# Attention with a feed-forward block: the softmax maxima move from SBUF into the first columns of the scores' PSUM bank

### What does this kernel compute?

```python
q = (_layernorm(x) @ Wq + bq).reshape(N, L, H, D)          # k, v from ctx_1024
energy = jnp.einsum('nqhd,nkhd->nhqk', q, k)
energy = jnp.where(mask == 0, -1e20, energy)
attn = jax.nn.softmax(energy / np.sqrt(D), axis=3)
out = jnp.einsum('nhqk,nkhd->nqhd', attn, v).reshape(N, L, E)
x = x + out @ Wo + bo
x = x + relu(_layernorm(x) @ W1 + b1) @ W2 + b2
```

### What does the change do?

The two small SBUF tiles `minus_max` and `max_rest` are given up. Both names become views of the first PSUM bank of `scores0`: columns 0 to 15 and 16 to 31 of head 0, whose plain scores the maximum of the first half has read by then. The maximum of the second half writes the same bank as that of the first, and now waits for its end. The four operations of the split are the same; each now reads PSUM, and one writes it.

```diff
-        minus_max, max_rest = sb("minus_max", [P, HEADS]), sb("max_rest", [P, HEADS])
...
+        minus_max, max_rest = scores[0][:, 0, 0:HEADS], scores[0][:, 0, HEADS:2 * HEADS]
...
                     for half in range(2):
                         alone(dve, dve_passed, scores_mm, st.count("B", 2 * GB, 2 * j + half + 1))
+                        if half == 1:
+                            alone(dve, dve_passed, max_done, st.count("B", 2 * GB, 2 * j + 1))
                         nc.vector.tensor_reduce(minus_max[:, half * 8:half * 8 + 8], scores[half][:, :, :], axis=AX.X,
                                                 op=ALU.max, negate=True).then_inc(max_done, 1)
...
-                    nc.vector.tensor_copy(max_parts[:, 0, :], minus_max[:, :]).then_inc(max_split, 1)
+                    nc.vector.tensor_copy(max_parts[:, 0, :], minus_max).then_inc(max_split, 1)
                     dve.wait_ge(max_split, st.count("B", 4 * GB, 4 * j + 1))
-                    nc.vector.tensor_tensor(max_rest[:, :], minus_max[:, :], max_parts[:, 0, :], ALU.subtract).then_inc(max_split, 1)
+                    nc.vector.tensor_tensor(max_rest, minus_max, max_parts[:, 0, :], ALU.subtract).then_inc(max_split, 1)
                     dve.wait_ge(max_split, st.count("B", 4 * GB, 4 * j + 2))
-                    nc.vector.tensor_copy(max_parts[:, 1, :], max_rest[:, :]).then_inc(max_split, 1)
+                    nc.vector.tensor_copy(max_parts[:, 1, :], max_rest).then_inc(max_split, 1)
                     dve.wait_ge(max_split, st.count("B", 4 * GB, 4 * j + 3))
-                    nc.vector.tensor_tensor(max_parts[:, 2, :], max_rest[:, :], max_parts[:, 1, :], ALU.subtract).then_inc(max_split, 1)
+                    nc.vector.tensor_tensor(max_parts[:, 2, :], max_rest, max_parts[:, 1, :], ALU.subtract).then_inc(max_split, 1)
```

### Where does the old version spend its time?

How to read it: one execution, slowest core, us unless ns; L and a number is a source line. 1 busy time by engine, 2 the same in 40 slices (tenths; PEclk the granted TensorE clock), 3 DMA queues, 4 the chain that set the end, 5 groups by cost and what they waited for, 6 DMA issues and landing times.

```text
span 898.8 us, 27292 instructions
## 1 busy us (share of the span) xinstructions
PE 817.1 (91%) x9024; PEld 766.9 (85%) x9024; DVE 781.8 (87%) x1358; ACT 461.5 (51%) x839; POOL 503.6 (56%) x490
## 2 busy tenths in 40 slices
PE   4577999999999999999999999999999999999886
PEld 3467998889888888988888899888889988889886
DVE  6856999999999999999999999999999999998663
ACT  4233555565545556554555555456555544655442
POOL 5444576655556666555666655566565556655230
PEclk9677999999999999999999999999999999999999
DMA  7443444443334444334444433344443334434110
GB/s 244 132 132 97 139 137 127 138 145 110 116 123 135 125 136 145 111 117 120 135 125 136 147 113 115 118 135 125 136 148 114 115 117 134 125 107 121 48 49 24
DMA packets 106494, 110.41 MB, mean 123 GB/s; under 512 B 13664, under 2 KB 93408, under 8 KB 106208
## 3 DMA queue, kind: packets, MB, share of 16 engines
q1 hardware_dynamic: 103200, 109.23, 40.6%
q10 hardware_dynamic: 3264, 0.79, 0.4%
HBM read 32.91 MB, written 8.39 MB: 46 GB/s over the span
## 4 chain that ended last, share of the span: by engine, by line
PE 70%; DVE 14%; issue 6%; ACT 3%; DMA 1%; POOL 1%; DVEq 1%; ACTq 0%; POOLq 0%; SPq 0%
PE bank_A L693 23%; PE bank_B L693 16%; PE scores L707 12%; PE bank_C L693 10%; DVE hid_lo L570 6%; PE attn_ps L744 5%; DVE minus_max L550 4%; PE bank_C L754 2%; PE bank_A L754 1%; ACT hid L434 1%; DVE max_parts L555 1%; ACT hid_hi L441 1%; DMA q_rows<-max_rows 1%; PE attn_ps L725 1%; DMA denom<-attn_raw 1%
## 5 line engine op out<-in xcount | busy, mean ns | idle before, releaser
L419 ACT ACTIVATE probs<-scores 128x1024 f32<-128x1024 f32 x128 | 127.2, 1021 | 122.6 <-PE scores L707 122.6
L550 DVE TENSOR_REDUCE minus_max<-scores 128x8 f32<-128x1024 f32 x128 | 150.4, 1215 | 17.0 <-PE scores L707 16.2
L693 PE MATMUL bank_A<-w_hi,hid_lo 128*128 128x256 f32 x512 | 150.5, 294 | 8.8 <-DVE hid_lo L570 8.7
L570 DVE TENSOR_TENSOR hid_lo<-hid,hid_hi 128x512 fp32r<-128x512 f32 x128 | 143.4, 1155 | 9.2 <-ACT hid_hi L441 9.1
L693 PE MATMUL bank_A<-w_lo,hid_hi 128*128 128x256 f32 x512 | 143.0, 279 | 0.0
L693 PE MATMUL bank_A<-w_hi,hid_hi 128*128 128x256 f32 x512 | 142.9, 279 | 0.0
L337 POOL TENSOR_TENSOR q_rest<-q_rest,q_parts 128x512 f32<-128x512 f32 x32 | 37.4, 1170 | 185.1 <-ACT q_parts L460 185.1
L608 DVE RECIPROCAL denom<-denom 128x256 f32<-128x256 f32 x64 | 111.0, 1737 | 3.7 <-DMA denom<-attn_raw 3.7
L693 PEld LDWEIGHTS bank_A<-w_hi,hid_lo 128*128 128x128 f32 x512 | 96.1, 188 | 14.5 <-ACT hid L434 10.9
L693 PEld LDWEIGHTS bank_A<-w_lo,hid_hi 128*128 128x128 f32 x512 | 96.4, 188 | 0.0
L693 PEld LDWEIGHTS bank_A<-w_hi,hid_hi 128*128 128x128 f32 x512 | 96.0, 188 | 0.0
(11 more groups left out here) (115 smaller groups left out, 2550.5 us busy)
## 6 DMA issues: line engine op xcount, KB each, us to landing
q_rows<-q_parts SPq DMA_DIRECT2D x192, 128.0 KB, 2.4
k_rows<-k_parts SPq DMA_DIRECT2D x192, 128.0 KB
x_in<-in_x SPq DMA_DIRECT2D x32, 256.0 KB, 2.7
ctx_in<-in_ctx_t SPq DMA_DIRECT2D x32, 256.0 KB, 2.9
x_res<-in_x SPq DMA_DIRECT2D x32, 256.0 KB, 2.7
numer<-attn_raw SPq DMA_DIRECT2D x32, 256.0 KB, 2.4
denom<-attn_raw SPq DMA_DIRECT2D x32, 256.0 KB, 2.4
out<-x_bias SPq DMA_DIRECT2D x32, 256.0 KB, 2.2
```

The source lines that it names most:

```text
L419: nc.scalar.activation(probs[:, half * 8:half * 8 + 8, :], scores[half][:, :, :], ACT.Exp, scale=SCORE_SCALE).then_inc(probs_done, 1)
L550: nc.vector.tensor_reduce(minus_max[:, half * 8:half * 8 + 8], scores[half][:, :, :], axis=AX.X, op=ALU.max, negate=True).then_inc(max_don ...
L570: nc.vector.tensor_tensor(hid_lo[:, 2 * i:2 * i + 2, :], hid[i % 3][:, :, :], hid_hi[:, 2 * i:2 * i + 2, :].bitcast(fp32), ALU.subtract).t ...
L693: ins = nc.tensor.matmul(out_ap, lhs(a, k), rhs(b, k), start=first and n == 0, stop=last and n == len(runs) - 1)
```

### What were the times without the change?

| | before |
|---|---|
| time, median of 3 runs | 896.32 us (895.53 to 897.21) |
| profiled execution | 900.64 us, span 898.8 us |
| TensorE (PE) matmuls busy | 817.1 us (91%) |
| VectorE (DVE) busy | 781.8 us (87%) |
| GpSimd (POOL) busy | 503.6 us (56%) |
| ScalarE (ACT) busy | 461.5 us (51%) |
| chain that ended last: PE, DVE | 70%, 14% of the span |

### What was predicted before the run?

It took PE as nearly full, with two waits set by DVE in each 26 us step. A 5 us gain from POOL's gap against 4 us lost at entry 0 gave about 1 us gained: 895 us, range 885 to 909.

### Did it help?

The changed kernel takes 900.04 us (median of 20 runs, 895.23 to 903.12) against 895.93 us of the kernel before beside it (20 runs, 894.38 to 901.26). A second series on another occasion gave 902.36 against 897.58 us, ratio 1.0052 (1.0029 to 1.0075). So the change makes the kernel slower by 0.4 to 0.5%.

What follows compares the result with a forecast made beforehand.

Steps and rivals of the forecast that it cites:

- the two waits of the small operations: First cast (0.84 us) and last subtraction (0.51 us) wait for POOL at SBUF; PSUM sources give back about 0.6 and 0.3 us.
- PSUM accesses: In the split of the maxima: the four small operations together pay an estimated 0.25 us for accessing PSUM.
- The new wait: In the maxima of entry 1: the second maximum waits for the first, adding 0.35 us.
- it must wait for the end of `attn_hi`: After the split, `hid_lo` still takes turns with POOL and waits for `attn_hi`, so only POOL's own gain gets through.
- coming too late for the gap between `attn_hi` and `attn_lo`: `hid_lo` misses the 0.18 us turn; each step waits some 0.7 us longer, 22 us in all, near 918 us.
- POOL's gap before `attn_hi`: On POOL: the gap of 0.35 us should close to 0.18, gaining 0.17 us a step, 5 us over about 31 steps.
- The maxima of entry 0: They end 0.2 to 0.3 us later, of which 0.1 to 0.15 us reaches the query projection: 4 us lost.

### Why the prediction of 895 us was wrong

The forecast was a gain of about 1 us, and a loss of 4 us was measured, inside the range but on the other side of the kernel before.

**What takes the time.** DVE and POOL take turns at SBUF: of two overlapping operations one waits until the other has ended. Behind the maxima of entry 1 the change moved one DVE operation, `hid_lo` (a rest of the hidden layer), from behind a POOL operation, `attn_hi` (the high part of the attention output), to 0.06 us ahead of it in the first step of each pair (the loop body holds two) and level with it within 0.01 us in the second. Where DVE goes first, `attn_hi` takes 1.10 to 1.18 us instead of 0.62, POOL's row ends 0.4 us later, and DVE waits 0.71 us for POOL's `n_rstd`, the scale of the layer norm. Its own row is then late when it comes to the maxima of entry 0 and to `xnT_lo`, for which the query projection on PE waits. In one execution of the changed kernel, second steps in which POOL lost the turn took 26.71 to 26.77 us, those in which it kept it 26.21 to 26.23 us: 0.5 us for 0.01 us of lead. PE waited for `hid_lo` in both, 0.80 to 0.90 us; the difference lay at entry 0, where it waited 0.36 to 0.42 us for the split and 0.23 to 0.26 us for `xnT_lo`, against 0.14 to 0.16 us for `xnT_lo` alone. Delaying `hid_lo` by under 0.1 us, with two useless subtractions in front of it, brought the mean step from 26.40 us in a trace of the changed kernel on the same chip to 26.21 us and the time from 902.36 to 896.87 us, level with 897.58 us for the kernel before.

**Right: the two waits of the small operations were turns, and PSUM frees them.** The forecast read the ends of the cast and the last subtraction, which fell on the ends of POOL's operations, as a wait for POOL. With PSUM sources the cast takes 175 ns (mean 597 before) and the subtraction 174 ns (316). The Trainium skill, page "SBUF — State Buffer", section "Who interferes with whom", says the same: a DVE instruction with two SBUF inputs contends with a GpSimd instruction that reads SBUF, one in a two-port mode, which a cast can enter, contends with GpSimd too, and one with at most one SBUF input outside those modes does not. The traces agree, with the 175 and 174 ns above.

**Wrong size: PSUM accesses were priced at 0.25 us for the four operations.** They cost 9 ns at most, in the one that also writes PSUM: 175, 183, 174 and 174 ns with PSUM, and 174 to 176 ns for undisturbed ones in SBUF. The new wait was priced at 0.35 us and costs 0.26 us (2.60 us for the two maxima instead of 2.34). So the split of entry 1 ended 0.74 us earlier and not 0.3. The Trainium skill, page "VectorE: DVE Perf Modes", section on the TRN2 errata, gives a PSUM source a fixed part of 120 cycles against 58 for SBUF; no run here shows such a difference at 16 elements.

**The step that failed: "it must wait for the end of `attn_hi`".** The forecast had `hid_lo` asked for near 4.15 us after the start of the maxima, behind the start of `attn_hi` at 3.83 us. It came at 3.77 us. The forecast knew the turns and named one way to lose by them, coming too late for the gap between `attn_hi` and `attn_lo`. It did not ask what happens if DVE comes first, though the arrival and the start of `attn_hi` were only 0.3 us apart in its own sum. Coming too late is real too, but it was priced at twice its cost, 0.7 us a step and 918 us in all: with `hid_lo` made to wait for the end of `attn_hi` by a semaphore, DVE came 0.33 us after that end, POOL had already gone on after 0.18 us, the mean step was 26.51 us against 26.17 before, and the kernel took 906.81 us.

**A gain that did not come: POOL's gap before `attn_hi`.** The forecast had POOL's gap of 0.35 us close to 0.18 once the cast is out of the way, 5 us in its sum. It is still 0.35 us with the cast gone from the turn, so this term was nothing. What holds the gap open was not looked for.

**The maxima of entry 0.** They were to end 0.2 to 0.3 us later, 4 us in the sum. The new wait alone, with both tiles left in SBUF, cost 2.1 us (898.54 against 896.46). In the changed kernel they came to lie behind a late row. From their start to the end of the split they took 3.75 us instead of 3.99 where the cast had met a POOL operation before (0.24 us shorter), and 3.75 instead of 3.58 where it had not (0.17 us longer). The longer ones fall on the second step of a pair, which has no slack (it ends 7.75 to 7.83 us after `xnT_lo` in every trace): there DVE idles 0.45 us before these maxima, in both kernels, at the end of the loop body. A DVE row that ends 0.6 us later at the query projection lengthens the second step by all of it (26.78 instead of 26.16 us), while 0.25 us later in the first step costs 0.12 us (26.30 instead of 26.18).

**The parts add up.** The wait between the maxima alone, in the kernel before, costs 0.33% (0.14 to 0.51). The PSUM place for the rest alone gains 0.29% (0.12 to 0.47). All of the change with `hid_lo` a little later, so that the turn is kept in second steps, is level with the kernel before (0.9992, 0.9972 to 1.0012). The turn makes the difference from there to 1.0052. `minus_max` alone in PSUM was not run, so these parts are not a full account. In the first pair of traces the steps account for 7.4 us over 20 steps and the time for 4.1 us; the profiled execution of the changed kernel was the slowest of its twenty, and what share of the steps keeps the turn in the others was not measured.

### What carries over to other kernels?

When two engines exclude each other on an operation, a shorter operation does not simply save its time: work out when the next operations of both engines now arrive, and in which order they go. If an arrival moves across that of the other engine, price both orders, and ask which engine has slack behind it. A part of a change that shortens the path but keeps the order (here only `max_rest` in PSUM: 894.25 against 896.46 us) can be worth more than the whole.

### What did the runs show of the hardware?

- The turn between DVE and POOL went by arrival within about 0.01 us: `hid_lo` 0.01 us after `attn_hi` waited for it (0.62 us for `attn_hi`), level with it or earlier it went first (1.10 to 1.18 us). Within one execution both orders occurred.
- With a DVE fill of 128x256 float32 in SBUF right ahead of it, `hid_lo` went first although its record starts 0.08 to 0.15 us after that of `attn_hi` (1.18 to 1.26 us). Behind a subtraction with a PSUM source, 0.01 us later was enough to lose the turn to POOL. Whether the fill itself held the turn was not tried.
- A semaphore from POOL's operation released the next DVE operation, which waits on two semaphores, 0.33 us after its end, and POOL's own next one after 0.18 us.
- Small DVE operations that do not wait for each other overlap: two added subtractions of 16 elements started 0.10 us apart, where each takes 0.17 us alone and one in a chain of semaphores comes every 0.21 us. With both in front of it the last subtraction ended 0.16 us later, and `hid_lo`, which did not wait for it, started less than 0.1 us later.
